# Second attention: fp32 distance products over 32 rows per head in place of split products over 64 rows

## The edit

The stack of a unit has 32 columns per head instead of 64: 16 features, the length and a constant, the rest zeros, in fp32, with no high and low parts. Four heads fill the 128 rows of one stack, so a unit has two stacks (q and k) instead of four; VectorE writes features and lengths into them directly, and GpSimd builds none. The distance products take fp32 operands over 32 rows per head, where they were fp32r over 64 rows.

```diff
@@ -1512,12 +1512,13 @@
 
 
     TILES = QC // P
-    KC = 64
+    KC = 32
     PAIRS = HG // 2
     UNITS = B * NG
     PERIODS = 2 * UNITS
     LOG_MIN = -64.0 * math.log(2.0)
-    STACKS = [(e, i) for e in range(PAIRS) for i in range(2)]
+    SIDES = 2
+    SPAN = TB * P
 
     def moved(j):
...
@@ -1526,7 +1527,7 @@
         if j % 2 == 0 and j // 2 + 1 < UNITS:
             out += [("qkv", j // 2 + 1, x) for x in range(2)]
         if j % 2 and (j + 1) // 2 < UNITS:
-            out += [("stack", (j + 1) // 2, i) for i in range(len(STACKS))]
+            out += [("stack", (j + 1) // 2, i) for i in range(SIDES)]
         if p == 4 and b + 1 < B:
             out += [("tokens", b + 1, x) for x in range(2)]
         if p < 2 and b:
...
@@ -1584,15 +1585,13 @@
         drop = sb("drop", [P, TB])
         xn = sb("xn", [P, TB, D])
         xnT = sb("xnT", [P, DC, L])
-        qk = sb("qk", [P, TB, HG, 2, DH])
         square = sb("square", [P, 2, TILES, HG, 2, DH])
-        len2 = sb("len2", [P, TB, HG, 2])
         gate = sb("gate", [P, 2, TB, HG * DH])
         gated = sb("gated", [P, TB, D])
-        stacks = sb("stacks", [P, len(STACKS), TB, 2 * KC])
+        stacks = sb("stacks", [P, SIDES * SPAN + KC])
         vg = sb("vg", [P, 2, HG, TB, 32])
-        qT = sb("qT", [P, 2, PAIRS, L], F32R)
-        kT = sb("kT", [P, 2, PAIRS, L], F32R)
+        qT = sb("qT", [P, 2, L])
+        kT = sb("kT", [P, 2, L])
         w = sb("w", [P, TB, HG, QC])
         oT = sb("oT", [P, QC])
         oTT = xn[:, 0:TILES, :].rearrange("p (c t) d -> p c (t d)", c=DC)
...
@@ -1632,6 +1630,16 @@
 
         def tile(b, t):
             return X[:, b * TB + t, :]
+
+        def features(x):
+
+            rows = stacks[:, 0:SIDES * SPAN].rearrange("p (a r n) -> p r a n", a=SIDES, n=KC)
+            return rows[:, x * TILES * HG:(x + 1) * TILES * HG, :, 0:DH]
+
+        def norms(x):
+
+            at = stacks[:, DH:DH + SIDES * (SPAN + 1)].rearrange("p (a n) -> p n a", a=SIDES)
+            return at[:, x * TILES * P:(x + 1) * TILES * P:KC, :]
 
         def q_part(t):
 
...
@@ -1677,46 +1685,19 @@
                     pool.tensor_tensor(xs, xs, b_out[:].unsqueeze(1).to_broadcast([P, TB, D]), ALU.add)
                     pool.drain().then_inc(s_xadd, 1)
 
-                def build(n, i):
-
-                    e, side = STACKS[i]
-                    heads = slice(2 * e, 2 * e + 2)
-                    src = qk[:, :, heads, side, :]
-                    norm = len2[:, :, heads, side:side + 1]
-                    st = stacks[:, i].rearrange("p t (h n) -> p t h n", h=2)
-                    hi2, lo, at = (DH, 2 * DH, 3 * DH + 2) if side else (2 * DH, DH, 3 * DH)
-                    pool.wait_ge(s_len, 2 * n + 2)
-                    if n:
-
-                        pool.wait_ge(s_qkT, len(STACKS) * (n - 1) + i + 1)
-                    pool.tensor_copy(st[:, :, :, 0:DH].bitcast(F32R), src)
-                    pool.tensor_copy(st[:, :, :, hi2:hi2 + DH].bitcast(F32R), src)
-                    pool.tensor_copy(st[:, :, :, at:at + 1].bitcast(F32R), norm)
-                    pool.drain()
-                    pool.tensor_tensor(st[:, :, :, lo:lo + DH], src, st[:, :, :, 0:DH], ALU.subtract)
-                    pool.tensor_tensor(st[:, :, :, at + 1:at + 2], norm, st[:, :, :, at:at + 1], ALU.subtract)
-                    pool.drain().then_inc(s_stack, 1)
-
                 pool.memset(vg[:], 0.0)
                 pool.memset(stacks[:], 0.0)
                 pool.drain()
-                for i, (e, side) in enumerate(STACKS):
-                    for h in range(2):
-                        at = h * KC + 3 * DH + (0 if side else 2)
-                        pool.memset(stacks[:, i, :, at:at + 2], 0.25 if side else 1.0)
+                rows = stacks[:, 0:SIDES * SPAN].rearrange("p (a r n) -> p a r n", a=SIDES, n=KC)
+                pool.memset(rows[:, 0, :, DH + 1:DH + 2], 1.0)
+                pool.memset(rows[:, 1, :, DH:DH + 1], 0.25)
                 pool.memset(vg[:, :, :, :, DH:DH + 1], 1.0)
                 pool.drain().then_inc(s_init, 1)
                 roots(0)
-                for i in range(len(STACKS)):
-                    build(0, i)
                 pool.wait_ge(s_w, WLOADS)
                 residual(0)
                 for j in range(PERIODS):
                     b, p = divmod(j, TB)
-                    n = j // 2 + 1
-                    if j % 2 == 0 and n < UNITS:
-                        for i in range(len(STACKS)):
-                            build(n, i)
                     if b + 1 < B:
                         if p == 1:
                             roots(b + 1)
@@ -1759,10 +1740,13 @@
                     bias = b_in[:, cols].rearrange("p (h n) -> p h n", h=HG).unsqueeze(1)
                     tiles = slice(x * TILES, (x + 1) * TILES)
                     R.wait_ready(dve, at, ())
-                    if n:
-                        dve.wait_ge(s_stack, len(STACKS) * n)
-                    v.tensor_tensor(qk[:, tiles].rearrange("p t h a d -> p t h (a d)"), got[:, :, :, 0:2 * DH],
-                                    bias[:, :, :, 0:2 * DH].to_broadcast([P, TILES, HG, 2 * DH]), ALU.add).then_inc(s_qk, 1)
+                    if n == 0 and x == 0:
+                        dve.wait_ge(s_init, 1)
+                    rows = features(x).rearrange("p (t h) a d -> p t h a d", h=HG)
+                    for a in range(SIDES):
+                        last = v.tensor_tensor(rows[:, :, :, a], got[:, :, :, a * DH:(a + 1) * DH],
+                                               bias[:, :, :, a * DH:(a + 1) * DH].to_broadcast([P, TILES, HG, DH]), ALU.add)
+                    last.then_inc(s_qk, 1)
                     if n > 1:
                         dve.wait_ge(s_pv, TB * 2 * (n - 1))
@@ -1775,18 +1759,14 @@
                 def lengths(n, x):
 
                     dve.wait_ge(s_square, 2 * n + x + 1)
-                    if n:
-                        dve.wait_ge(s_stack, len(STACKS) * n)
-                    mine = len2[:, x * TILES:(x + 1) * TILES]
-                    v.tensor_reduce(mine.rearrange("p t h a -> p (t h a)"),
-                                    square[:, x].rearrange("p t h a d -> p (t h a) d"), AX_X, ALU.add).then_inc(s_len, 1)
+                    v.tensor_reduce(norms(x), square[:, x].rearrange("p t h a d -> p (t h) a d"), AX_X, ALU.add
+                                    ).then_inc(s_len, 1)
 
                 def operand(n, i):
 
                     at = AT["stack", n, i]
-                    e, side = STACKS[i]
                     R.wait_ready(dve, at, ())
-                    v.tensor_copy((kT if side else qT)[:, n % 2, e, :], slot(at)).then_inc(R.free[at % SLOTS], 1)
+                    v.tensor_copy((kT if i else qT)[:, n % 2, :], slot(at)).then_inc(R.free[at % SLOTS], 1)
                     dve.drain().then_inc(s_qkT, 1)
 
                 def bound(j, m):
...
@@ -1909,8 +1888,7 @@
                     act.wait_ge(s_qk, 2 * n + x + 1)
                     if n:
                         act.wait_ge(s_len, 2 * n)
-                    s.activation(square[:, x].rearrange("p t h a d -> p (t h a d)"),
-                                 qk[:, x * TILES:(x + 1) * TILES].rearrange("p t h a d -> p (t h a d)"), ACT.Square
+                    s.activation(square[:, x].rearrange("p t h a d -> p (t h) a d"), features(x), ACT.Square
                                  ).then_inc(s_square, 1)
 
                 s.preload_act_table_set("natural_log")
@@ -1963,13 +1941,13 @@
 
                         u, qc = divmod(j, 2)
                         if qc == 0 and x == 0:
-                            pe.wait_ge(s_qkT, len(STACKS) * (u + 1))
+                            pe.wait_ge(s_qkT, SIDES * (u + 1))
                         for e in range(PAIRS):
                             R.wait_free(pe, n + e, ())
                             for h in range(2):
-                                at = slice(KC * h, KC * h + KC)
-                                last = pe.matmul(slot(n + e)[:, h * QC:(h + 1) * QC], kT[at, u % 2, e, x * P:(x + 1) * P],
-                                                 qT[at, u % 2, e, qc * QC:(qc + 1) * QC], start=True, stop=True)
+                                at = slice(KC * (2 * e + h), KC * (2 * e + h + 1))
+                                last = pe.matmul(slot(n + e)[:, h * QC:(h + 1) * QC], kT[at, u % 2, x * P:(x + 1) * P],
+                                                 qT[at, u % 2, qc * QC:(qc + 1) * QC], start=True, stop=True)
                             last.then_inc(R.ready[(n + e) % SLOTS], 1)
                     elif what in ("tokens", "turn"):
 
@@ -1998,10 +1976,11 @@
                         last.then_inc(R.ready[n % SLOTS], 1)
                     elif what == "stack":
 
-                        pe.wait_ge(s_stack, len(STACKS) * j + x + 1)
+                        pe.wait_ge(s_len, 2 * (j + 1))
                         R.wait_free(pe, n, ())
```

(11 more changed lines are left out.)

## The computation

```python
q2 = jnp.sum(Q * Q, axis=-1, keepdims=True)
k2 = jnp.sum(K * K, axis=-1, keepdims=True)
sq = q2 + jnp.swapaxes(k2, -1, -2) - 2.0 * jnp.einsum('bhqd,bhkd->bhqk', Q, K)
dist = jnp.sqrt(jnp.maximum(sq, 0.0))
W = (SHEP_EPS + dist) ** (-SHEP_P)
W = W / (SHEP_EPS + jnp.sum(W, axis=-1, keepdims=True))
return jnp.einsum('bhqk,bhkd->bhqd', W, V)
```

## Where the time went without the edit

| what | value |
|---|---|
| time, median of 3 runs | 3931.84 us (3926.96 to 3935.29) |
| the profiled execution: its own time, its span | 3926.37 us, 3924.5 us |
| busy over the span: TensorE, VectorE, ScalarE, GpSimd | 87%, 65%, 57%, 27% |
| squares of the second attention (L1851), starts of first and last | 1802.8 us, 2941.2 us |
| 1850 to 2800 us: VectorE, ScalarE, TensorE busy | 904 us, 860 us, 701 us of 950 |
| granted clock of TensorE in the same stretch | 0.79 to 0.81 of full |

### One profiled run, no edit

The page is one execution under the profiler, slowest core; times in us unless marked ns, Lnnn a source line. Parts: engine busy times, 40 slices in busy tenths (PEclk is TensorE's granted clock), DMA queues, the critical chain, the costliest instruction groups (busy, mean ns, idle before and its releaser), DMA issues. The chain is left out here.

```text
span 3924.5 us, 55078 instructions
## 1 busy us (share of the span) xinstructions
PE 3426.8 (87%) x21412; PEld 2521.5 (64%) x21412; DVE 2560.2 (65%) x4350; ACT 2220.2 (57%) x2873; POOL 1042.7 (27%) x924
## 2 busy tenths in 40 slices
PE   4999999889999999977767777767767999999998
PEld 3555555478888899963333333333326888889998
DVE  5777777554433455548999999999995443335554
ACT  1666666543222344427998998998993322233443
POOL 3333233100122012125552552551320002200212
PEclk7999999999999999988878878878878999999999
DMA  3000000010010134330000000000001001013342
GB/s 123 1 1 1 1 1 1 1 65 6 29 37 28 39 117 105 95 77 1 1 1 1 1 1 1 1 1 1 1 1 65 6 22 37 24 45 91 93 111 40
DMA packets 86805, 124.88 MB, mean 32 GB/s; under 512 B 7767, under 2 KB 73257, under 8 KB 86544
## 3 DMA queue, kind: packets, MB, share of 16 engines
q1 hardware_dynamic: 68880, 100.18, 7.5%
q0 software_dynamic: 17664, 21.17, 3.2%
HBM read 85.15 MB, written 42.55 MB: 33 GB/s over the span
## 5 line engine op out<-in xcount | busy, mean ns | idle before, releaser
L1851 DVE TENSOR_TENSOR b_w<-b_w 128x2048 f32<-128x2048 f32 x256 | 583.3, 2309 | 24.0 <-ACT b_w L1929 15.9
L1888 ACT ACTIVATE b_w<-b_ring 128x1024 f32<-128x1024 f32 x512 | 481.8, 1051 | 94.9 <-PE b_ring L1971 94.7
L1929 ACT ACTIVATE b_w<-b_w 128x2048 f32<-128x2048 f32 x256 | 468.1, 1897 | 1.4
L1401 ACT ACTIVATE f2hid<-f2ring 128x512 f32<-128x512 f32 (+2 forms) x256 | 132.3, 517 | 577.4 <-PE f2ring L1481 560.4
L1401 ACT ACTIVATE f1hid<-f1ring 128x512 f32<-128x512 f32 (+2 forms) x256 | 132.4, 517 | 576.5 <-PE f1ring L1481 559.5
L1319 DVE TENSOR_TENSOR f2hid<-f2hid,f2ring 128x512 f32<-128x512 f32 (+2 forms) x256 | 150.1, 586 | 439.7 <-ACT f2hid L1401 439.5
L1319 DVE TENSOR_TENSOR f1hid<-f1hid,f1ring 128x512 f32<-128x512 f32 (+2 forms) x256 | 150.1, 586 | 439.2 <-ACT f1hid L1401 439.1
L1959 PE MATMUL b_acc<-b_w,b_vg 128*32 128x512 f32 x2048 | 318.9, 704 | 127.3 <-DVE b_w L1851 126.6
L1795 DVE TENSOR_SCALAR b_w<-b_w 128x2048 f32<-128x2048 f32 x256 | 324.2, 1311 | 31.7 <-ACT b_w L1888 31.3
L625 ACT ACTIVATE a_prob<-a_wide 128x1024 f32<-128x1024 f32 (+1 forms) x320 | 292.6, 943 | 84.3 <-PE a_wide L731 58.2
L1481 PE MATMUL f1ring<-f1xh,f1wg 128*128 128x512 f32 (+2 forms) x1536 | 326.1, 354 | 10.3 <-DVE f1xh L1302 8.1
(11 more groups left out here) (342 smaller groups left out, 6913.1 us busy)
## 6 DMA issues: line engine op xcount, KB each, us to landing
X<-expert_in SPq DMA_DIRECT2D x16, 650.0 KB, 5.2
expert_in<-a_zeros SPq DMA_DIRECT2D x8, 650.0 KB, 9.8
X<-in_x SPq DMA_DIRECT2D x4, 1024.0 KB, 10.3
x_mid<-X SPq DMA_DIRECT2D x8, 512.0 KB, 3.1
f1raw_x<-in_rd SPq DMA_DIRECT2D x4, 1024.0 KB, 5.5
f1raw_xf<-in_rg SPq DMA_DIRECT2D x4, 1024.0 KB, 4.9
f1raw_xf<-in_ru SPq DMA_DIRECT2D x4, 1024.0 KB, 7.0
f1raw_g<-in_rg SPq DMA_DIRECT2D x4, 1024.0 KB, 4.9
```

Of the source, the lines that this page charges most:

```text
L1401: s_eng.activation(hid[:, s % 2, 0:n], slot(step)[:, 0:n], ACT.Silu).then_inc(s_silu, 1)
L1851: v.tensor_tensor(one(m), one(m), one(m), ALU.mult).then_inc(s_wts, 1)
L1888: s.activation(w[:, m, 2 * pair:2 * pair + 2, :].rearrange("p h n -> p (h n)"), slot(at + pair), ACT.Ln, scale=SHEP_EPS ** -2).then_inc(R. ...
L1929: s.activation(one(m), one(m), ACT.Sigmoid, scale=-0.5).then_inc(s_sig, 1)
```

## A guess before measuring

ScalarE and VectorE were taken as close to full in the second attention; 1.2 us lost in even periods, 1.6 won in odd ones, 6 us net, with the start about 11 us: 3921 us, range 3875 to 4000.

## On the chip

About level: a run takes 0.2% less time than it did.

| what | before | after |
|---|---|---|
| time, median of 20 runs each | 3933.53 us (3926.96 to 3938.28) | 3924.58 us (3918.05 to 3932.98) |
| ratio to before, 95% interval | | 0.998 (0.9974 to 0.9987) |
| span of the profiled execution | 3924.5 us | 3923.9 us |
| first instructions of the second attention to its first sigmoids (table loads of ScalarE) | 53.85 us | 48.72 us |
| the 31 periods from first to last sigmoids' table load | 1123.85 us | 1120.83 us |

A forecast was written before the change was run, and what follows sets the result against it.

The forecast's parts named there:

- two terms for the periods: Second attention: 1.2 us lost in each even period and 1.6 us won in each odd one.
- The start: Start of the second attention: the four builds in a row go, some 5 us saved.
- The odd periods: Second attention: 2.4 us freed on VectorE where ScalarE's gaps are, 1.6 us won in each odd period.
- The step behind it: TensorE, four row groups side by side: about 1.0 us more per key tile, 2.1 in all, just VectorE's 2.2.
- The even periods: Second attention: first logarithm, often at half clock, some 1 us later; 1.2 us lost in each even period.
- two more bias operations: VectorE: four of 0.41 us for two of 0.68, 0.28 us, costing 0.3 us in each even period.
- The net of the periods: Second attention, even and odd periods together: 16 times 0.4 us, 6 us won.
- GpSimd: Builds removed from GpSimd: no engine with little slack waits for them in steady state; no size given.
- The other side: A key tile's pairs run in turn, 2.0 us; logarithms stretch 3 us per period; about 4020 us; slower 0.38.

## Looking back

### Why the prediction was right in the time and half right in its terms

The main cause: two large parts of the change nearly cancel. Sparing VectorE two of four operand copies per unit takes 47.5 us off beside fp32r distance products and 27.5 beside fp32 ones; making the distance products fp32 costs 41.6 us with two copies and 21.6 with four. The changed kernel took 3930.45 us with fp32r products and all four copies, 3882.97 with fp32r products and two copies, 3952.05 with fp32 products and four copies, and 3924.58 as it stands, 9 us under the 3933.53 of before. Of this small net 5.1 us are the shorter start of the stage, and 3 to 10 us are lost again when GpSimd's builds are put back. The forecast of 3921 us (11 us less) came close, in good part by luck: its two terms for the periods were both too large, what they came to lay elsewhere, and the builds had no term.

In what follows a period is 512 queries of four heads; in an even one VectorE also takes out the projections of the next unit, in an odd one it copies that unit's operands.

- The start. It was forecast that 5 us go with the four builds in a row ahead of the first distances. From the first instructions of the stage to its first sigmoids it was 53.85 us before and 48.72 after, 5.1 us less. Right. (The first logarithm came 6.5 us sooner after the last length, and the first 16 logarithms took 0.9 us longer.)
- The odd periods. It was forecast that 2.4 us of copies freed on VectorE give 1.6 us per odd period. Without the sixth period of each batch, told of in the last section, eleven odd periods fell from 403.1 to 393.8 us, 0.85 us each: the term that was mis-sized. The step behind it took TensorE's 2.1 us per key tile to be just VectorE's pace of 2.2, and so no limit. (That working speaks of 1.0 us more per key tile, which its own 2.1 us doesn't bear out: the distance products of a tile took 0.73 us before and 1.14 to 1.38 after.) In the trace after, values and distance products follow each other without a gap, at 2.06 to 2.32 us, and the last values product starts 1.2 us after its square is done. At equal paces a queue without slack doesn't make up what it lost at its start. With fp32r products alone put back an ordinary odd period took 32.77 us instead of 34.58.
- The even periods. It was forecast that each loses 1.2 us, by a first logarithm that comes later. Without the fifth of each batch twelve even periods rose from 425.5 to 435.0 us, 0.79 us each. The direction and the place were right (the wait ahead of the first logarithm went from 0.23 to 1.09 us in one such period), the size two thirds. ScalarE there, ahead of its first logarithms, before:

```profile
2182.70 1.94 ACT L1888 ACTIVATE b_w<-b_ring 128x1024 f32<-128x1024 f32 x2 [0.23 <-PE b_ring L1971]
```

and after:

```profile
2179.11 4.00 ACT L1867 ACTIVATE b_w<-b_ring 128x1024 f32<-128x1024 f32 x4 [1.09 <-PE b_ring L1949]
```

The 0.3 us that two more bias operations were to add is smaller too: a pair of them took 0.75 us where one took 0.68, 0.14 us per even period.

- The net of the periods. It was forecast at 6 us, 0.4 us for a pair of an even and an odd one. The ordinary periods come out even (9.5 us lost, 9.3 won). The 3.0 us that the 31 periods gained lie in the fifth and sixth of each batch, 295.2 us before and 292.0 after, where in three of the four batches an addition on GpSimd strikes at another moment; no step of the forecast led there.
- GpSimd. It was forecast that nobody with little slack waits for its builds, and they were given no term. The waits cost nothing, as forecast: the 74 us in which TensorE waited for builds before were idle time of an engine that was not needed then, except at the start. But the builds themselves were not free. With them put back, and nobody waiting for them, the kernel took 3927.78 us, 3.2 us more, and 0.9994 of before (0.9984 to 1.0004); by the two profiles its periods took 9.5 us more. A term left at nothing measured 3 to 10 us, as much as the net.
- The other side. About 4020 us was forecast if the two pairs of heads of a key tile ran one after the other. In an ordinary odd period the first five key tiles ran with four heads side by side. The pairs of the last three came one by one, five of them in 4.79 us, and there ScalarE's logarithms didn't wait for them (eight in 7.44 us, as before). TensorE after, around a tile whose second pair came by itself:

```profile
2251.32 1.13 PE L1949 MATMUL b_ring<-b_qT,b_kT 32*128 32x512 f32 x4 [1.29 <-ACT b_w L1867]
2252.38 1.06 PE L1937 MATMUL b_acc<-b_w,b_vg 128*32 128x512 f32 x8
2253.38 1.14 PE L1949 MATMUL b_ring<-b_qT,b_kT 32*128 32x512 f32 x8
```

Two heads (four instructions) took 1.13 us and four heads 1.14, both at a granted clock of 1.00. That is what the Trainium skill says in "TensorEngine Tiling (Array Packing)", Key Properties: tiles operate independently, and different tiles can run their matmuls in parallel. The trace agrees, for fp32 over four groups of 32 rows.

What the prediction lacked was the sight of the two large sums under the small one. Two of four copies were worth three to five times the net (27.5 and 47.5 us), the products two to five times (21.6 and 41.6). Weighed apart, they would have told that one half of the change was worth doing by itself, if its precision were enough: with fp32r over 32 rows the low parts of features and lengths are dropped.

### What to carry to other kernels

Where two engines take turns in holding up a third, the prices of two edits don't add: copies on VectorE were worth 47.5 us beside quick products and 27.5 beside slow ones (with TensorE's clock different too), so measure each part with the other one undone. An engine whose work per tile rises to exactly the pace of the others has stopped being free, although its average still shows slack (TensorE busy 758 of 950 us, 1850 to 2800, after the change): look for rows without idle time in its queue. A wait that a change removes (74 us of TensorE waiting for GpSimd) is worth nothing until the engine that sets the period is seen to wait behind it; the work taken off may still be worth something by what it did to a neighbour (GpSimd's builds, 3 to 10 us beside VectorE). And where two large terms nearly cancel, small terms that were left out decide the net.

### What the runs showed of the hardware

One addition on GpSimd (the residual, 128x2048 with two inputs; three of them run beside the periods) stops VectorE for over 4 us, and the change only moved where it strikes. Before, VectorE in the fifth period of the second batch (timeline):

```profile
2260.80 9.38 DVE L1795 TENSOR_SCALAR b_w<-b_w 128x2048 f32<-128x2048 f32 x4
```

GpSimd at the same time:

```profile
2263.74 5.35 POOL L1677 TENSOR_TENSOR X<-X,b_b_out 128x2048 f32<-128x2048 f32 x1
```

After, VectorE in the same period:

```profile
2250.66 8.83 DVE L1830 TENSOR_TENSOR b_w<-b_w 128x2048 f32<-128x2048 f32 x2
```

GpSimd at the same time, after:

```profile
2251.38 5.96 POOL L1685 TENSOR_TENSOR X<-X,b_b_out 128x2048 f32<-128x2048 f32 x1
```

Four bounds take 4.62 us elsewhere, here 9.38; two squares 4.49, here 8.83. Before, the delay fell into the bounds and showed in the sixth period (35.29 and 39.94 us for the fifth and sixth); without builds ahead of it the addition comes earlier, into the squares, and shows in the fifth (40.22 and 34.72). The pair is 75.2 us before and 74.9 after in the second batch and in the third, 75.2 and 73.3 in the first, 69.6 and 68.8 in the fourth, which has no such addition. So it accounts for much of the sums by even and odd, and the three pairs with an addition hold 2.5 of the 3.0 us that the periods gained as a whole. The Trainium skill has it in "SBUF — State Buffer", the section on SBUF's two separate sides: VectorE and GpSimd share one pair of ports, and of a GpSimd operation that reads SBUF and a VectorE operation with two inputs there (or one in a two-port mode) the one that starts first holds the pair for its whole length, and the other blocks. The trace agrees for the squares: the two are 4.3 us longer, and end 2.15 us, about one square, behind the addition's end at 2257.34 us; the addition, 4.53 us long at the start of the stage, where no square ran, took 5.96 here, having begun during the first square.

The granted clock shows in the products too. After, TensorE's granted clock was 0.50, the 1.2 GHz level, from 2200 to 2212 us, with gaps of 4.4, 1.6, 1.6 and 0.3 us ahead of four values products of 1.93 us; from 2214 to 2228 us, in a queue with one gap of 0.26 us, it was 1.00 and the same products took 1.06. The mean over the program was 0.942 after, 0.923 before and 0.910 with fp32r products, the fastest of the three.
